# First attention: scores as plain fp32 matmuls on four row groups instead of three float32r products

## The edit

The scores of a head become one fp32 matmul on its row group of 32 partitions. ScalarE writes the projected keys directly into the tile that the scores read, one tile for each parity of the sequence; GpSimd writes the masked queries whole with one multiplication. The tiles and operations for the high and low parts of queries and keys go, with their semaphores, and so does the padding of the keys from 361 to 362 columns in the scores.

```diff
-        queries, split_queries = ph.sb("queries", [P, WC, S]), ph.sb("split_queries", [P, WC, 2, S])
-        keys = ph.sb("keys", [P, WC, KEYS])
-        qT = [[ph.sb(f"qT{q}_{part}", [P, WC, 2, S], R) for part in ("high", "low")] for q in range(2)]
-        kT = [[ph.sb(f"kT{q}_{part}", [P, WC, EVEN], R) for part in ("high", "low")] for q in range(2)]
+        queries = ph.sb("queries", [P, WC, S])
+        qT, kT = [ph.sb(f"qT{q}", [P, WC, 2, S]) for q in range(2)], [ph.sb(f"kT{q}", [P, WC, KEYS]) for q in range(2)]
...
                     need(pe, masked_ready, 4 * quad)
-                    pe.wait_ge(qT_ready, 2 * (b + 1))
-                    pe.wait_ge(kT_ready, 4 * b + (2 if quad % QUADS < 2 else 4))
-                    for j, (left, right) in enumerate(((0, 0), (0, 1), (1, 0))):
-                        for g in range(4):
-                            _, c, _, par = head_of(4 * quad + g)
-                            rows = slice(ROWS * g, ROWS * (g + 1))
-                            made = nc.tensor.matmul(psS[g][0:S, 0:EVEN], qT[q][left][rows, c, par, :], kT[q][right][rows, c, :],
-                                                    start=j == 0, stop=j == 2)
-                            if j == 2:
-                                made.then_inc(scored, 1)
+                    pe.wait_ge(qT_ready, b + 1)
+                    pe.wait_ge(piece_taken, by_act["k0" if quad % QUADS < 2 else "k1", b])
+                    for g in range(4):
+                        _, c, _, par = head_of(4 * quad + g)
+                        rows = slice(ROWS * g, ROWS * (g + 1))
+                        nc.tensor.matmul(psS[g][0:S, 0:KEYS], qT[q][rows, c, par, :], kT[q][rows, c, :], start=True, stop=True).then_inc(scored, 1)
...
                         c = int(kind[1])
-                        need(act, kT_ready, 4 * b - 2 + 2 * c)
-                        nc.scalar.activation(keys[:, c, :], psP[:, 0:KEYS], ACT.Identity, bias=bk[:, c:c + 1]).then_inc(keys_ready, 1)
-                        act.wait_ge(keys_ready, 2 * b + c + 1)
-                        act.sem_inc(piece_taken, 1)
-                        return
-                    if kind[0] == "v":
+                        need(act, scored, HEADS * (b - 1))
+                        last = nc.scalar.activation(kT[q][:, c, :], psP[:, 0:KEYS], ACT.Identity, bias=bk[:, c:c + 1])
+                    elif kind[0] == "v":
...
-                    step.then(pool.tensor_tensor(split_queries[:], queries[:].unsqueeze(2).to_broadcast([P, WC, 2, S]),
-                                                 pick[:].unsqueeze(1).unsqueeze(3).to_broadcast([P, WC, 2, S]), ALU.mult))
-                    pool.tensor_copy(high[:], split_queries[:]).then_inc(qT_ready, 1)
-                    pool.wait_ge(qT_ready, 2 * b + 1)
-                    pool.tensor_tensor(low[:], split_queries[:], high[:].bitcast(F32), ALU.subtract).then_inc(qT_ready, 1)
-
-                def split_k(b, c):
-                    high, low = kT[b % 2]
-                    pool.wait_ge(keys_ready, 2 * b + c + 1)
-                    if b > 1:
-                        pool.wait_ge(scored, HEADS * (b - 1))
-                    pool.tensor_copy(high[:, c, 0:KEYS], keys[:, c, :]).then_inc(kT_ready, 1)
-                    pool.wait_ge(kT_ready, 4 * b + 2 * c + 1)
-                    pool.tensor_tensor(low[:, c, 0:KEYS], keys[:, c, :], high[:, c, 0:KEYS].bitcast(F32), ALU.subtract).then_inc(kT_ready, 1)
+                    need(pool, scored, HEADS * (b - 1))
+                    pool.tensor_tensor(qT[b % 2][:], queries[:].unsqueeze(2).to_broadcast([P, WC, 2, S]),
+                                       pick[:].unsqueeze(1).unsqueeze(3).to_broadcast([P, WC, 2, S]), ALU.mult).then_inc(qT_ready, 1)
```

More of the change, by code:

```diff
@@ L502, in narrow_attention_phase @@
         names = ("split_high", "w_split", "loaded", "ctx_in", "ctx_split", "mask_in", "off_ready", "blank", "ints_ready",
-                 "const_steps", "pool_steps", "bv_wide", "bv_times_wo", "bo_ready", "piece_ready", "piece_taken", "queries_ready", "keys_ready",
-                 "qT_ready", "kT_ready", "scored", "masked_ready", "probs_ready", "probs_turned", "copied_by_dve",
+                 "const_steps", "bv_wide", "bv_times_wo", "bo_ready", "piece_ready", "piece_taken", "queries_ready",
+                 "qT_ready", "scored", "masked_ready", "probs_ready", "probs_turned", "copied_by_dve",
                  "copied_by_act", "quad_done", "inv_ready", "inv_wide", "o_ready", "x_shifted", "x_done")
         (split_high, w_split, loaded, ctx_in, ctx_split, mask_in, off_ready, blank, ints_ready,
-         const_steps, pool_steps, bv_wide, bv_times_wo, bo_ready, piece_ready, piece_taken, queries_ready, keys_ready,
-         qT_ready, kT_ready, scored, masked_ready, probs_ready, probs_turned, copied_by_dve,
+         const_steps, bv_wide, bv_times_wo, bo_ready, piece_ready, piece_taken, queries_ready,
+         qT_ready, scored, masked_ready, probs_ready, probs_turned, copied_by_dve,
          copied_by_act, quad_done, inv_ready, inv_wide, o_ready, x_shifted, x_done) = map(ph.sem, names)
@@ L656, in take @@
                     if kind == "q":
-                        need(act, qT_ready, 2 * b)
+                        need(act, qT_ready, b)
                         for c in range(WC):
@@ L704, in _ @@
                 act.wait_ge(const_steps, 5)
-                act.wait_ge(blank, 10)
+                act.wait_ge(blank, 6)
                 for kind, b in order[:6]:
@@ L803, in _ @@
             def _(pool):
-                step = Steps(pool, pool_steps)
                 def split_ctx(b):
@@ L813, in split_ctx, with part_q @@
                     pool.tensor_tensor(low[:, :, 0:KEYS], ctx_raw[:], high[:, :, 0:KEYS].bitcast(F32), ALU.subtract).then_inc(ctx_split, 1)
-                def split_q(b):
-                    high, low = qT[b % 2]
+                def part_q(b):
                     pool.wait_ge(queries_ready, 2 * (b + 1))
-                    if b > 1:
-                        pool.wait_ge(scored, HEADS * (b - 1))
-                    step.then(pool.tensor_tensor(split_queries[:], queries[:].unsqueeze(2).to_broadcast([P, WC, 2, S]),
-                                                 pick[:].unsqueeze(1).unsqueeze(3).to_broadcast([P, WC, 2, S]), ALU.mult))
-                    pool.tensor_copy(high[:], split_queries[:]).then_inc(qT_ready, 1)
-                    pool.wait_ge(qT_ready, 2 * b + 1)
-                    pool.tensor_tensor(low[:], split_queries[:], high[:].bitcast(F32), ALU.subtract).then_inc(qT_ready, 1)
-                def split_k(b, c):
-                    high, low = kT[b % 2]
-                    pool.wait_ge(keys_ready, 2 * b + c + 1)
-                    if b > 1:
-                        pool.wait_ge(scored, HEADS * (b - 1))
-                    pool.tensor_copy(high[:, c, 0:KEYS], keys[:, c, :]).then_inc(kT_ready, 1)
-                    pool.wait_ge(kT_ready, 4 * b + 2 * c + 1)
-                    pool.tensor_tensor(low[:, c, 0:KEYS], keys[:, c, :], high[:, c, 0:KEYS].bitcast(F32), ALU.subtract).then_inc(kT_ready, 1)
+                    need(pool, scored, HEADS * (b - 1))
+                    pool.tensor_tensor(qT[b % 2][:], queries[:].unsqueeze(2).to_broadcast([P, WC, 2, S]),
+                                       pick[:].unsqueeze(1).unsqueeze(3).to_broadcast([P, WC, 2, S]), ALU.mult).then_inc(qT_ready, 1)
                 def take_mask(b):
@@ L852, in _ @@
                 for q in range(2):
-                    for x in ctxT[q] + kT[q]:
+                    for x in ctxT[q]:
                         pool.memset(x[:, :, KEYS:EVEN].bitcast(F32), 0.0).then_inc(blank, 1)
@@ L860, in _ @@
                 take_mask(0)
-                split_q(0)
-                for c in range(WC):
-                    split_k(0, c)
+                part_q(0)
                 split_ctx(1)
@@ L869, in _ @@
                     if b + 1 < B:
-                        split_q(b + 1)
-                        for c in range(WC):
-                            split_k(b + 1, c)
+                        part_q(b + 1)
                         take_mask(b + 1)
```

## What the kernel has to compute

```python
q = split_heads(query @ Wq + bq) / jnp.sqrt(jnp.float32(dh))
k = split_heads(key @ Wk + bk)
v = split_heads(value @ Wv + bv)
scores = jnp.einsum('bhqd,bhkd->bhqk', q, k)
scores = jnp.where(mask[:, None, :, :], jnp.float32(-1e+18), scores)
attn = jax.nn.softmax(scores, axis=-1)
ctx = jnp.einsum('bhqk,bhkd->bhqd', attn, v)
...
return ctx @ Wo + bo
```

## Baseline

| What | Value |
|---|---|
| median of three runs | 2158.47 us |
| profiled execution | 2159.88 us, span 2157.8 us |
| busy over the span | TensorE 78%, VectorE 59%, ScalarE 47%, GpSimd 38% |
| window 180 to 200 us (first attention) | TensorE 19.68, VectorE 15.30, ScalarE 15.35, GpSimd 10.78 us busy; granted clock 1.00 |
| first attention's loop | first scores at 65.64 us, activity falls in the window from 340 to 360 us |

### One profiled run, no edit

The page is one execution under the profiler, slowest core; times in us unless marked ns, Lnnn a source line. Parts: engine busy times, 40 slices in busy tenths (PEclk is TensorE's granted clock), DMA queues, the critical chain, the costliest instruction groups (busy, mean ns, idle before and its releaser), DMA issues. The chain is left out here.

```text
span 2157.8 us, 44277 instructions
## 1 busy us (share of the span) xinstructions
PE 1683.2 (78%) x14814; PEld 1312.6 (61%) x14814; DVE 1268.1 (59%) x3144; ACT 1022.7 (47%) x2428; POOL 818.7 (38%) x804
## 2 busy tenths in 40 slices
PE   2999996289948882189999999999999546999850
PEld 1777774277738772056666666666666346888840
DVE  3577776466635664545555555555555455888865
ACT  1577774132205551155555555555555214666620
POOL 2555551200014544354333333443332006666644
PEclk9999998599959996599999999999999857999985
DMA  2100000300015652300000000000000014555622
GB/s 63 30 25 25 25 18 2 102 1 0 0 52 174 190 181 65 106 21 8 8 9 8 15 8 8 8 9 8 8 2 1 1 31 153 201 204 203 199 89 70
DMA packets 72523, 125.78 MB, mean 58 GB/s; under 512 B 16894, under 2 KB 52458, under 8 KB 67242
## 3 DMA queue, kind: packets, MB, share of 16 engines
q1 hardware_dynamic: 54890, 63.07, 9.6%
q0 software_dynamic: 17472, 60.60, 8.7%
HBM read 108.95 MB, written 14.64 MB: 57 GB/s over the span
## 5 line engine op out<-in xcount | busy, mean ns | idle before, releaser
L1142 DVE CUSTOM_DVE_ANT_0 attn_masked<-attn_psS,attn_off 100x361 f32<-100x361 f32 x256 | 135.6, 530 | 332.0 <-PE attn_psS L1010 332.0
L1093 ACT ACTIVATE attn_probs<-attn_masked,attn_least 100x361 f32<-100x361 f32 x256 | 153.1, 598 | 203.2 <-DVE attn_least L1142 200.3
L1247 POOL TENSOR_TENSOR attn_rms<-attn_rms,minus_half 128x16 f32<-128x16 f32 (+1 forms) x64 | 186.7, 2918 | 5.3
L692 ACT ACTIVATE attn_probs<-attn_masked,attn_least 100x361 f32<-100x361 f32 x256 | 151.5, 594 | 22.8 <-DVE attn_least L739 14.9
L1254 POOL COPY attn_wide_inv<-attn_inv 100x512 f32<-100x512 f32 x32 | 24.8, 773 | 285.1 <-DVE attn_inv L1153 285.1
L739 DVE CUSTOM_DVE_ANT_0 attn_masked<-attn_psS,attn_off 100x361 f32<-100x361 f32 x256 | 121.0, 525 | 15.8 <-PE attn_psS L593 15.8
L745 DVE COPY attn_probsT<-attn_psT 128x300 f32<-128x300 f32 x224 | 96.3, 465 | 54.1 <-PE attn_psT L603 54.1
L448 PE MATMUL attn_psP<-attn_wv_high,attn_ctxT_high 128*128 128x512 f32 (+3 forms) x288 | 115.5, 401 | 14.5 <-ACT attn_v L1072 5.5
L448 PE MATMUL experts_ps<-experts_xsT_high,experts_w_high 128*128 128x256 f32 x320 | 98.4, 308 | 34.5 <-ACT experts_whole L1836 24.0
L1148 DVE COPY attn_probsT<-attn_psT 128x300 f32<-128x300 f32 x256 | 119.2, 466 | 1.3 <-PE attn_psT L1016 1.3
L1868 DVE TENSOR_TENSOR experts_hid_low<-experts_whole,experts_hid_high 128x256 fp32r<-128x256 f32 (+1 forms) x224 | 96.3, 430 | 38.9 <-ACT experts_hid_high L1832 33.5
(11 more groups left out here) (344 smaller groups left out, 5499.8 us busy)
## 6 DMA issues: line engine op xcount, KB each, us to landing
experts_ew_raw<-in_L_ffn_ew_dram SPq DMA_DIRECT2D x48, 512.0 KB, 4.7
attn_ctx_raw<-in_ctx_dram SPq DMA_DIRECT2D x32, 361.0 KB, 3.0
results_dram<-experts_ys SPq DMA_DIRECT2D x20, 256.0 KB
results_dram<-experts_ys SPq DMA_DIRECT2D x16, 250.0 KB
rows_dram<-x_normed SPq DMA_DIRECT2D x2, 1600.0 KB
shared_w<-in_L_ffn_sw_dram SPq DMA_DIRECT2D x6, 512.0 KB, 6.6
x_tokens<-in_x_dram SPq DMA_DIRECT2D x1, 1600.0 KB
out_dram<-x_tokens SPq DMA_DIRECT2D x4, 400.0 KB
```

The lines of the kernel that those rows point to most:

```text
L692: nc.scalar.activation(probs[:, i % 8, :], masked[:, i % 4, :], ACT.Exp, bias=least[:, q, h:h + 1], scale=-1.0, accum_out=total[:, q, h:h ...
L1093: nc.scalar.activation(probs[:, i % 4, :], masked[:, i % 2, :], ACT.Exp, bias=least[:, h:h + 1], scale=-1.0, accum_out=total[:, h:h + 1]). ...
L1142: nc.vector.tensor_tensor_reduce(masked[:, i % 2, :], psS[i % 2][0:S, 0:KEYS], off[:, b % 2, :], 1.0, 3e38, ALU.add, ALU.min, least[:, h:h ...
L1247: pool.tensor_tensor(rms[0:rows, t, :], rms[0:rows, t, :], core.half[0:rows, 0:HEADS], ALU.pow).then_inc(rms_ready, 1)
```

## A guess before measuring

The prediction took TensorE to bound the first attention: scores blocks growing 0.10 us x 64 gave about +6.5 us, all on the path, with nothing credited for lighter GpSimd and ScalarE. It forecast 2165 us, range 2153 to 2177.

## Measured

The edit hardly moved the run time (+0.35%).

The changed kernel takes 2170.07 us (median of 20 runs, 2164.05 to 2176.09) against 2163.6 us before on the same chip: a ratio of 1.0035, 95% interval 1.0024 to 1.0045, which is 7.6 us of 2163.6 (5.2 to 9.7). The two medians differ by 6.5 us, which lies in that interval too.

What follows compares the result with a forecast made beforehand.

Steps and rivals of the forecast that it cites:

- the price of the new block: First attention's scores: four fp32 matmuls hold TensorE 0.78 us per block, assuming four row groups overlap as two do.
- the staggered start: First attention's scores: four fp32 groups start staggered, some 0.6 us more per block, about +40 us; slower by over 0.5%: 0.27.
- The scores' wait for the masking: First attention: TensorE waits 25 times, 8.5 us in all, for a buffer the slower block frees later too; credited nothing.
- within 0.5%: Whole kernel: time changes by no more than 0.5% either way; chance 0.63.
- the growth of the block: First attention's scores on TensorE: block grows from 0.68 to 0.78 us, 0.10 us x 64, about +6.5 us.

## Looking back

### Why the prediction was right

- **The main cause.** The kernel became 7.6 us slower (ratio 1.0035) because four fp32 matmuls hold TensorE for 0.79 to 0.80 us per block of four heads, where three rounds of float32r matmuls held it for 0.67 to 0.68. That is 0.12 us in each of 64 blocks, 7.7 us in sum, on the engine that sets the pace. Making GpSimd split the queries and keys again, with the fp32 scores kept and waiting for the splits, left the mean step of the loop at 4.544 us against 4.539, and the kernel at 2168.13 us, 1.0033 of the time before. ScalarE's way of writing the keys was not tested by itself; as the step grows by no more than the block, nothing is left for it to explain.
- **TensorE bounds the loop.** The prediction read this from 19.68 busy us of 20, with the other engines at 10.8 to 15.4. It holds in both directions. Making the scores twice added 0.61 us to a step for 0.61 us of work on TensorE; making them as a single float32r product took 0.45 us off three steps of four and 0.24 off the fourth, where TensorE's transposes came up against VectorE's copies.
- **Four row groups overlap as two do.** The prediction took the price of the new block, 0.78 us, from a pair of fp32 scores on two row groups in the second attention. It came to 0.79 to 0.80 us; the staggered start that it feared, some 0.6 us more a block, isn't there. A second set of four matmuls added 0.61 us for 361 columns, 1.7 ns a column, all four heads together.
- **Fewer matmuls isn't less time.** Three rounds of float32r matmuls became one set of fp32 matmuls. A block of three rounds held TensorE for 0.67 to 0.68 us and one of a single round for 0.34, so each further round costs about 0.165 us; a set of fp32 matmuls costs 0.61 us, 3.7 times that. So three rounds, 0.50 us, are cheaper. The Trainium skill's "FP8 and Floating Point Precision", section "TensorE Precision Notes", says that true FP32 takes four passes through the array. The 3.7 measured here is near that if a float32r round is one pass, which no run here shows by itself.
- **The splits were worth nothing.** GpSimd lost 71 us of work (818.7 to 747.7), which waited for queries from ScalarE before and after (27.6 and 28.9 us). The scores' wait for the masking fell from 8.5 to 7.4 us, yet the steps grew by all that the block grew. Putting the splits back made the loop's 64 steps 0.3 us longer in sum, so leaving them out saved no more than that.
- **Size.** The prediction said +6.5 us and 2165 us, with "within 0.5%" as the likeliest outcome. The loss of 0.35% lies there, and the direction is that of the sum. The term that was a little small is the growth of the block, 0.10 us forecast and 0.12 measured: both prices were read from single blocks, 0.68 us where the loop has 0.67 to 0.68, and 0.78 us from two row groups where four take 0.79 to 0.80. Why four take 0.02 us more than two stays open. The gap between 2165 and 2170.07 us is nearly all in the base: the median before was 2158.47 us over three runs and is 2163.6 over twenty. That the two medians differ by the very 6.5 us of the forecast is closer than its terms deserve, and so partly luck; the loop's steps say 7.7.

### What to carry to other kernels

Where TensorE sets the pace, price a switch between fp32 and a float32r split by TensorE's time per column: three products cost less than one fp32 matmul here, and the split's elementwise work was worth nothing here, with its engine ahead of need. Read the price from a place in the same trace that already runs the new form, and count the steps of the loop. When a difference of a third of a per cent must be explained, compare the loop's steps, in a stretch at one granted clock, and not the ends of two profiles, whose untouched parts differed by 5 us.

### What was not expected

The loop's start differs by 4 us between profiles, and the change alone does not account for it. In the profiles of the kernel before, of the single product and of the doubled scores, the projections ahead of the loop run with records of 0.51 us, and the first scores begin at 65.6 to 65.8 us. In those of the changed kernel and of the one with the splits kept the same records last 0.33 us, and the first scores begin at 61.6 us. Two such records of before and two of after:

```profile
54.46 0.51 PE L449 MATMUL attn_psP<-attn_ctxT_low,attn_wk_high 128*128 128x362 f32 x1
54.76 0.50 PE L450 MATMUL attn_psP<-attn_ctxT_high,attn_wk_low 128*128 128x362 f32 x1
```

```profile
54.15 0.33 PE L449 MATMUL attn_psP<-attn_ctxT_low,attn_wk_high 128*128 128x362 f32 x1
54.32 0.33 PE L450 MATMUL attn_psP<-attn_ctxT_high,attn_wk_low 128*128 128x362 f32 x1
```

The windows from 54 to 56 us show a granted clock of 1.00 in both, but in the kernel before that is no measurement. Its trace has no record of the granted clock ahead of 78.0 us, where full clock begins, and a window without a record counts as 1.00. In the other two of its kind the first record, at full clock, begins at 74.7 us (single product) and 80.0 us (doubled scores); in the two with short records, at 53.2 us (changed kernel) and 52.9 us (splits kept). The starts agree: 362 columns in 0.30 us are 1.2 columns a ns, the lower level of 1.2 GHz, and in 0.165 us 2.2 a ns, near the upper of 2.4 GHz. So the late start is a late rise of TensorE's clock. In the changed kernel the clock also fell again, to 1.2 GHz from 63.5 to 70.3 us:

```profile
64.00:66.00 2.00, 1.57 (x9) 0.52 (x10) 0.39 (x3) 1.48 (x6) 0.29 (x1) 0.50 0.01 4
```

From the first to the fifth scores block it took 18.2 us before, 16.9 us after, and 14.6 us with the splits kept, where the clock stayed up. That is why the mean step is taken from the fifth block on.

What makes the clock rise early or late stays open: TensorE began this work, behind a wait of 6.3 to 6.5 us, at 49.54 us before and at 49.42 us after, kernels with and without the splits are found in both kinds, and the kernel with doubled scores, which differs from the changed one in the scores alone, is of the other kind. With one profile of each kernel, nothing shows that a kernel keeps to its kind. If the changed kernel always started early, part of the loss would be hidden; that the steps' 7.7 us agree with the 7.6 us measured over 20 runs speaks against it, but does not prove it.
